# Inverse root of nine layer norms on ScalarE as exponential of a logarithm, and table loads at other places

## The chip, the cores and the metric

The kernel runs on one Trainium2 chip, on 8 cores at once. Each core takes 4 of the 32 sequences (64 tokens of 128 features each, 256 tokens in all) and exchanges nothing with the others. The metric is the device time in microseconds (us) of the slowest core. ScalarE evaluates functions such as exponential, square root or hyperbolic tangent from tables; an instruction `ACT_TABLE_LOAD` in its queue brings another set of tables in.

## The reference

Four layers, each an attention-like part and a feed-forward part, each fed by a layer norm without weights and added back to `x`:

```python
def _layernorm(x, axis=-1, eps=1e-05):
    m = jnp.mean(x, axis=axis, keepdims=True)
    v = jnp.var(x, axis=axis, keepdims=True)
    return (x - m) / jnp.sqrt(v + eps)
...
x = x + _L0_xattn_ref(_layernorm(x), ctx, ...)   # attention, 16 heads
x = x + _L0_ffn_ref(_layernorm(x), ...)          # low-rank feed-forward, gelu
x = x + _L1_xattn_ref(_layernorm(x), ctx, ...)   # LSTM over the 64 tokens, attends to ctx at each
x = x + _L1_ffn_ref(_layernorm(x), ...)          # 8 experts and a shared one
x = x + _L2_xattn_ref(_layernorm(x), ctx, ...)   # mLSTM, with a norm per head (eps 1e-6)
x = x + _L2_ffn_ref(_layernorm(x), ...)          # quantised feed-forward with a convolution
x = x + _L3_xattn_ref(ctx, ctx, _layernorm(x), mask, ...)   # attention at sampled places
x = x + _L3_ffn_ref(_layernorm(x), ...)          # 8 experts, the best 2 taken
```

## The kernel before

Activations lie transposed, 128 features on the partitions and tokens along the free axis. Each engine has one queue of instructions that run strictly in the order in which the program writes them; semaphores tie the queues together. The order is written out by hand: every stage is a Python generator for each engine that yields numbers of "units", and `side_by_side`, `merged` and `in_thirds` interleave the generators by these numbers.

The program has three parts. **The beginning**: norm 0 over all 256 tokens, projections and attention for the first quarter of the tokens, norm 1, a feed-forward, norm 2, each of the last two over 64 columns. **The LSTM**: 64 steps that depend on each other, and in their gaps the remaining tokens of layer 0 and, from the middle on, layers 1 to 2 for the first half of the tokens (`c == 0`). **The rest**: layers 1 to 3 for the second half (`c == 1`: stages `norm4`, `mix4`, `norm5`, `lstm5`, `heads5`, `norm6`, `ffn6`, `norm7`), which stand one behind the other; beside them `norm7` and the sampled attention `d7` of the first half; then `d7` of the second half, the last norm over all tokens (norm8 here) and the experts of layer 3 (`m8`).

Norms exist in two kinds. `lnc_*` serve the norms in the gaps of the LSTM and all of `c == 0`; they take the inverse root by Newton steps on GpSimd. `ln_*` serve nine norms: 0, 1 and 2 at the beginning, `norm4`, `norm5`, `heads5`, `norm6` and `norm7` for `c == 1`, and norm8. Such a norm is this chain: TensorE centres (`L160`), ScalarE squares (`L172`), TensorE averages the squares (`L164`), ScalarE takes the square root (`L174`), VectorE the reciprocal (`L177`) and multiplies (`L182`), and TensorE's next product reads that. Where `alone` is set (`norm7` and norm8) TensorE also has filler products (`l_fill`, `L811`) whose results nobody reads: one after the centring, three after the variance, and, behind a wait for `ln_std`, five more.

Between the norms of `c == 1` stand pieces of `d7` of the first half: TensorE spreads places (`L1870`), ScalarE takes an absolute value (`L1976`), VectorE turns it to weights (`L1939`), TensorE samples (`L1855`); ScalarE's `L1969` is the exponential of the scores. `L1057` and `L1182` are the experts' tanh, `L1565` to `L1568` the forget gate's logarithm in `lstm5`, `L1635` the first reduction of `ffn6`, `L1477` a product of `lstm5`. No table load is written in the program; loads are put ahead of the first instruction that needs another set.

## Time and profile before

| | us |
|---|---|
| median of 3 runs | 502.69 (501.71 to 504.16) |
| profiled execution, device time | 502.26 |
| its span on the slowest core (core 2) | 500.7 |
| spans of the other cores | 495.5 to 500.2 |
| busy in it: TensorE, VectorE, ScalarE | 389.4, 276.6, 165.4 |

The span runs from the first instruction to the last on a core. The profiled execution's time is 1.6 us more than its longest span, and lies within the spread of the runs. A row of the timeline gives the start, the length, the engine, the line, output and input, and in brackets how long the engine had been idle before it and what released it. Neighbouring instructions of one kind may be merged to one row (`x4`).

### The profile page before, as it was taken

Reading aid. Unit: us, or ns where it says so; the run is one execution under the profiler, and the core shown is the slowest. Engines: PE = TensorE matmul, PEld = TensorE weight load, DVE = VectorE, ACT = ScalarE, POOL = GpSimd, SP = SyncE. Lnnn points to the kernel's source line nnn. Section 1 sums busy time; section 2 is a strip of 40 time slices with the busy share of each in tenths; the row PEclk is TensorE's granted clock in tenths of the full one; section 3 lists DMA queues with packets and bytes.
Section 4 is the critical chain, followed back from the end, with each engine's and each line's share of the span. In section 5 each row is a group of like instructions: output and inputs, shape, how many; then the busy total and the mean of one; then the engine's idle time right before and its main releaser. Section 6 shows DMA issues by size and latency. Waiting matters only on the chain.

```text
span 500.7 us, 18271 instructions; the slowest of 8 cores (495.5 to 500.7 us)
## 1 busy us (share of the span) xinstructions
PE 389.4 (78%) x7780; PEld 261.7 (52%) x7780; DVE 276.6 (55%) x1066; ACT 165.4 (33%) x587; POOL 57.5 (11%) x183
## 2 busy tenths in 40 slices
PE   3476988787788888789989988886797865674797
PEld 2464455544545444566656544443686643452475
DVE  1321555656575566657755565665264456355754
ACT  2026253322434332323332233343215234352211
POOL 1540013322110001340012002000100000000000
PEclk9695599977899997979996679996578555977999
DMA  8200243342320000000000000000000000000000
GB/s 223 72 4 1 83 113 91 100 109 72 105 79 3 3 3 2 3 3 3 3 4 1 3 3 3 1 3 2 2 0 3 0 3 0 1 3 0 2 0 12
DMA packets 3825, 14.04 MB, mean 28 GB/s; under 512 B 544, under 2 KB 672, under 8 KB 3488
## 3 DMA queue, kind: packets, MB, share of 16 engines
q1 hardware_dynamic: 3744, 12.87, 9.1%
q8 instruction: 62, 1.02, 0.8%
q14 instruction: 19, 0.16, 0.1%
HBM read 12.73 MB, written 0.13 MB: 26 GB/s over the span
## 4 chain that ended last, share of the span: by engine, by line
PE 46%; DVE 27%; ACT 16%; issue 9%; DMA 2%; POOL 1%; POOLq 0%; SPq 0%; DVEq 0%
PE ps L817 5%; PE ps L811 4%; PE ps L828 4%; ACT l_p L882 4%; PE ps L848 4%; DVE l_uv L862 3%; DVE l_pt L871 3%; ACT l_tt L878 3%; PE ps L293 2%; DVE l_ct L864 2%; ACT l_tc L880 2%; DVE l_nmax L869 2%; DVE l_tt L863 2%; DVE l_hm L867 2%; DMA pack_attn<-in_attn 2%
## 5 line engine op out<-in xcount | busy, mean ns | idle before, releaser
L811 PE MATMUL ps<-l_fill 128*128 128x384 bf16 x222 | 55.9, 369 | 1.2 <-ACT ln_r L174 0.8
L828 PE MATMUL ps<-l_cq,l_hm 128*4 128x64 f32 x512 | 20.2, 234 | 24.2 <-DVE l_hm L867 24.0
L882 ACT ACTIVATE l_p<-ps,l_nmax 128x65 f32<-128x65 f32 x64 | 20.3, 317 | 53.4 <-DVE l_nmax L869 53.2
L862 DVE SCALAR_TENSOR_TENSOR l_uv<-l_tt 128x64 f32<-128x64 f32 x64 | 16.4, 256 | 35.8 <-ACT l_tt L878 35.7
L878 ACT ACTIVATE l_tt<-ps 128x96 f32<-128x96 f32 x64 | 16.1, 251 | 46.9 <-PE ps L817 46.2
L885 ACT ACTIVATE l_y<-ps,l_rcp 128x32 f32<-128x32 f32 x64 | 18.4, 288 | 39.6 <-PE ps L848 38.0
L817 PE MATMUL ps<-pack_lstm,l_attn 128*4 128x128 f32 x504 | 28.0, 298 | 2.8 <-DVE l_attn L874 1.4
L803 PE MATMUL ps<-pack_lstm,xn 128*4 128x128 f32 x512 | 29.2, 306 | 1.2 <-DVE xn L182 1.2
L811 PEld LDWEIGHTS ps<-l_fill 128*128 128x128 bf16 x222 | 20.0, 107 | 19.1 <-issue 11.0
L833 PE MATMUL ps<-pack_lstm,l_hm 128*32 128x128 f32 x512 | 29.2, 301 | 0.0
L870 DVE TENSOR_TENSOR l_ch<-l_cw,ps 128x256 f32<-128x256 f32 x64 | 27.0, 422 | 2.9 <-PE ps L833 2.8
L880 ACT ACTIVATE l_tc<-l_ct 128x4 f32<-128x4 f32 x64 | 13.2, 206 | 46.4 <-DVE l_ct L864 46.4
L838 PE MATMUL ps<-pack_lstm,l_hm 128*4 128x128 f32 x504 | 28.4, 299 | 0.0
L869 DVE TENSOR_REDUCE l_nmax<-ps 128x1 f32<-128x65 f32 x64 | 14.4, 225 | 23.5 <-PE ps L828 22.9
L874 DVE STREAM_TRANSPOSE l_attn<-l_y 128x32 f32<-128x32 f32 x64 | 13.5, 212 | 22.0 <-ACT l_y L885 21.4
L828 PEld LDWEIGHTS ps<-l_cq,l_hm 128*4 128x4 f32 x512 | 7.0, 84 | 34.1 <-DVE l_hm L867 33.2
L177 DVE RECIPROCAL ln_r<-ln_r 128x124 f32<-128x124 f32 (+3 forms) x9 | 9.3, 1031 | 28.1 <-ACT ln_r L174 28.1
L234 POOL TENSOR_SCALAR lnc_y<-lnc_v 64x2 int32<-64x2 int32 (+3 forms) x9 | 1.7, 187 | 199.5 <-DVE lnc_v L223 199.5
L848 PE MATMUL ps<-l_ch,l_pt 128*4 128x32 f32 x1024 | 20.2, 199 | 4.9 <-DVE l_pt L871 0.3
L841 PE MATMUL ps<-l_sum,pack_lstm 128*4 128x1 f32 x512 | 13.6, 165 | 12.2 <-ACT l_p L882 12.0
L841 PEld LDWEIGHTS ps<-l_sum,pack_lstm 128*4 128x4 f32 x512 | 7.2, 85 | 28.9 <-ACT l_p L882 26.8
L1976 ACT ACTIVATE shared<-ps,pack_mid 128x512 f32<-128x512 f32 x20 | 13.4, 686 | 13.5 <-PE ps L1870 13.3
(397 smaller groups left out, 867.0 us busy)
## 6 DMA issues: line engine op xcount, KB each, us to landing
pack_moe<-in_moe SPq DMA_DIRECT2D x16, 433.0 KB, 3.6
pack_lstm<-in_lstm SPq DMA_DIRECT2D x1, 1634.5 KB, 14.3
pack_attn<-in_attn SPq DMA_DIRECT2D x1, 1048.5 KB, 8.9
pack_mid<-in_mid SPq DMA_DIRECT2D x2, 485.5 KB, 3.5
pack_mid<-in_mid SPq DMA_DIRECT2D x2, 485.0 KB, 3.6
pack_first<-in_first SPq DMA_DIRECT2D x1, 448.0 KB, 4.0
pack_ffn<-in_ffn SPq DMA_DIRECT2D x1, 402.5 KB, 10.1
out_x<-pack_first SPq DMA_DIRECT2D x1, 128.0 KB, 1.9
```

The lines of the kernel that those rows point to most:

```text
L803: nc.tensor.matmul(g[32 * j:32 * j + B], xn[:, t:TOK:T], w_x[:, j, :], start=True, stop=False)
L811: nc.tensor.matmul(ps[:, SC, 128:128 + FILL], l_fill16[:, 0:128], l_fill16[:, 0:FILL], start=True, stop=True)
L817: mm = nc.tensor.matmul(g[32 * j:32 * j + B], l_attn[:, t - 1, 0:B], w_a[:, j, :], start=False, stop=True)
L828: mm = nc.tensor.matmul(score[32 * j:32 * j + B, 0:T], l_hm[:, cut(j, B)], l_cq[:, cut(j, T)], start=False, stop=True)
L833: mm = nc.tensor.matmul(hpart[t % 2][32 * b:32 * b + 32], l_h[:, b:b + 1].broadcast_to([128, 32]), v["wout_h"], start=True, stop=True)
L838: nc.tensor.matmul(g[32 * j:32 * j + B], l_h, w_h[:, j, :], start=False, stop=False)
L848: mm = nc.tensor.matmul(ctxt[t % 2][32 * j:32 * j + B], l_pt[:, 32 * k:32 * k + B], l_ch[:, k, cut(j, 32)], start=k == 0, stop=k == 1)
L862: nc.vector.scalar_tensor_tensor(l_uv[:, :, :], l_tt[:, 0:2, :], 1.0, l_tt[:, 2:5:2, :], ALU.add, ALU.mult).wait_op(l_tanh_ready, t + 1, G ...
L869: nc.vector.tensor_reduce(l_nmax[:, :], score, AX.X, ALU.max, negate=True).wait_op(l_scored, t + 1, GE).then_inc(l_max_ready, 1)
L870: nc.vector.tensor_tensor(l_ch[:, :, :], l_cw[:, :, :], spread(hpart[t % 2], 1, 2), ALU.add).wait_op(l_hp_ready, t + 1, GE).then_inc(l_ch_ ...
L878: nc.scalar.activation(l_tt[:, 0:3, :].rearrange("p a b -> p (a b)"), gates_of(t)[:, 0:96], ACT.Tanh, scale=0.5).wait_op(l_gates_ready, t ...
L882: nc.scalar.activation(l_p[:, :], score, ACT.Exp, bias=l_nmax[:, :], accum_out=l_sum[:, :]).wait_op(l_max_ready, t + 1, GE).then_inc(l_exp ...
```

## The change

The square root (`L174`) becomes a logarithm of variance plus epsilon, written to `ln_r`; a second ScalarE instruction, which waits for the first through the new semaphore `ln_log`, takes the exponential of -0.5 times that, in place, 128 partitions by the norm's columns, and only it raises `ln_std`. VectorE's reciprocal is gone and its multiply waits for `ln_std` itself. `table(function)` is a one-column ScalarE instruction of the given function, whose only use is that the set of that function is loaded there. It stands ahead of the square where `early` is false (norms 0, 1, 2, `norm7`, norm8), and by hand at three places for `c == 1`: at the start of the second half, after `mix4`, and after `norm6` (with Tanh).

```diff
+        def table(function):
+            at = next(tables)
+            nc.scalar.activation(table_of[:, at:at + 1], eps_ln[:, :], function)
+
-        def ln_scalar(act, h, n, cols, eps):
+        def ln_scalar(act, h, n, cols, eps, early=False):
             yield h
+            if not early:
+                table(ACT.Ln)
             nc.scalar.activation(ln_q[:, 0:cols], ps[:, LNB, 0:cols], ACT.Square).wait_op(ln_centred, n + 1, GE).then_inc(ln_squared, 1)
             yield h + 1
-            nc.scalar.activation(ln_r[:, 0:cols], ps[:, LNB, 256:256 + cols], ACT.Sqrt, bias=eps[:, :]).wait_op(ln_var, n + 1, GE).then_inc(ln_std, 1)
+            r = ln_r[:, 0:cols]
+            nc.scalar.activation(r, ps[:, LNB, 256:256 + cols], ACT.Ln, bias=eps[:, :]).wait_op(ln_var, n + 1, GE).then_inc(ln_log, 1)
+            nc.scalar.activation(r, r, ACT.Exp, scale=-0.5).wait_op(ln_log, next(ln_logs), GE).then_inc(ln_std, 1)
 
         def ln_vector(dve, n, cols, dst):
-            begin(nc.vector.reciprocal(ln_r[:, 0:cols], ln_r[:, 0:cols]).wait_op(ln_std, n + 1, GE))
             shape = list(dst.shape)
...
-            end(nc.vector.tensor_tensor(dst, c, r, ALU.mult)).then_inc(ln_done, 1)
+            nc.vector.tensor_tensor(dst, c, r, ALU.mult).wait_op(ln_std, n + 1, GE).then_inc(ln_done, 1)
...
-                return ln_scalar(act, u[stage]["at"], ln_index(c, which), cols, eps)
-
+                return ln_scalar(act, u[stage]["at"], ln_index(c, which), cols, eps, early=which < 4)
+
+            if c == 1:
+                table(ACT.Ln)
             yield from norm("norm4", 0, na, eps_ln)
             if c == 0:
                 yield from ms_scalar(act, u["mix4"])
             else:
                 yield from mx_scalar(act, u["mix4"]["at"], c)
+                table(ACT.Ln)
             yield from norm("norm5", 1, na, eps_ln)
             yield from l5_scalar(act, u["lstm5"], c)
             yield from norm("heads5", 2, na, eps_head)
             yield from norm("norm6", 3, na, eps_ln)
+            if c == 1:
+                table(ACT.Tanh)
             yield from b6_scalar(act, u["ffn6"], c)
```

The compiler's loads are not in the lists below. The compiled program before has 16 of them, the changed one 10: ahead of the first instruction; ahead of the gelu between norms 1 and 2 (`L527` of before), of norm 2's new Ln and of the first tanh of the LSTM; ahead of the three new Ln of the second half's start, of `mix4`'s end and of `norm7`; ahead of the first tanh of `mix4`; ahead of the new Tanh after `norm6`; and ahead of the tanh of `m8`. No load stands any more behind the square of a norm, ahead of `L1566` or ahead of `L1969`.

ScalarE's queue from the last tanh of `mix4` to the forget gate, before (`L172` and `L174` are `norm5`, `L1976` is `d7`):

```order
L1057 ACTIVATE mx_th<-ps 128x248 x2
L1976 ACTIVATE shared<-ps,pack_mid 128x512 x2
L172 ACTIVATE ln_q<-ps 128x124
L174 ACTIVATE ln_r<-ps,eps_ln 128x124
L1976 ACTIVATE shared<-ps,pack_mid 128x512
L1565 ACTIVATE l_fa<-l_gate 128x8
L1566 ACTIVATE l_fa<-l_fa 128x8
L1568 ACTIVATE l_fa<-l_fa 128x8
```

The same place in the changed kernel (`L176` is the one-column instruction, `L182` the square, `L185` the logarithm, `L186` the exponential; lines further down are the old ones plus 11):

```order
L1068 ACTIVATE mx_th<-ps 128x248 x2
L176 ACTIVATE table_of<-eps_ln 128x1
L1987 ACTIVATE shared<-ps,pack_mid 128x512 x2
L182 ACTIVATE ln_q<-ps 128x124
L185 ACTIVATE ln_r<-ps,eps_ln 128x124
L186 ACTIVATE ln_r<-ln_r 128x124
L1987 ACTIVATE shared<-ps,pack_mid 128x512
L1576 ACTIVATE l_fa<-l_gate 128x8
L1577 ACTIVATE l_fa<-l_fa 128x8
L1579 ACTIVATE l_fa<-l_fa 128x8
```

The new one-column instruction stands between the tanh and the two pieces of `d7`, and the exponential between the logarithm and the third piece.

ScalarE's queue at `norm6` and behind it, before (`L1966` and `L1969` are `d7`, `L1727` belongs to `ffn6`):

```order
L172 ACTIVATE ln_q<-ps 128x124
L174 ACTIVATE ln_r<-ps,eps_ln 128x124
L1976 ACTIVATE shared<-ps,pack_mid 128x512
L1966 COPY shared<-ps 128x320
L1969 ACTIVATE d_sc<-d_sc 128x40
L1727 COPY b_xqt<-ps 128x124
```

The same place in the changed kernel:

```order
L182 ACTIVATE ln_q<-ps 128x124
L185 ACTIVATE ln_r<-ps,eps_ln 128x124
L186 ACTIVATE ln_r<-ln_r 128x124
L176 ACTIVATE table_of<-eps_ln 128x1
L1987 ACTIVATE shared<-ps,pack_mid 128x512
L1977 COPY shared<-ps 128x320
L1980 ACTIVATE d_sc<-d_sc 128x40
L1738 COPY b_xqt<-ps 128x124
```

The one-column Tanh stands ahead of the piece of `d7` that before followed the square root directly.

VectorE's queue at the same place, before (`L1635` is the first row of `ffn6`):

```order
L1932 TENSOR_REDUCE d_ctok<-shared 128x64
L177 RECIPROCAL ln_r<-ln_r 128x124
L182 TENSOR_TENSOR b_xn<-ps,ln_r 128x124
L1939 TENSOR_SCALAR shared<-shared 128x512
L1635 TENSOR_REDUCE b_amax<-ps 62x2
L1637 TENSOR_SCALAR b_back<-b_amax 62x2
```

And in the changed kernel (`L193` is the multiply):

```order
L1943 TENSOR_REDUCE d_ctok<-shared 128x64
L193 TENSOR_TENSOR b_xn<-ps,ln_r 128x124
L1950 TENSOR_SCALAR shared<-shared 128x512
L1646 TENSOR_REDUCE b_amax<-ps 62x2
L1648 TENSOR_SCALAR b_back<-b_amax 62x2
```

Only the reciprocal is gone; VectorE's piece of `d7` (`L1939`, now `L1950`) still stands between the multiply and `ffn6`.

## Rows read from the trace of the kernel before

**Rows 1.** The page: its head, the granted clock in 40 slices, the chain by engine

```profile
span 500.7 us, 18271 instructions; the slowest of 8 cores (495.5 to 500.7 us)
...
PEclk9695599977899997979996679996578555977999
...
PE 46%; DVE 27%; ACT 16%; issue 9%; DMA 2%; POOL 1%; POOLq 0%; SPq 0%; DVEq 0%
```

**Rows 2.** Groups by line and shape, VectorE's reciprocal: count, busy us, mean ns, idle before

```profile
L177 DVE RECIPROCAL ln_r<-ln_r 128x124 f32<-128x124 f32 x4 | 3.7, 928 | 8.4 <-ACT ln_r L174 8.4
...
L177 DVE RECIPROCAL ln_r<-ln_r 128x256 f32<-128x256 f32 x2 | 3.5, 1753 | 11.0 <-ACT ln_r L174 11.0
...
L177 DVE RECIPROCAL ln_r<-ln_r 128x64 f32<-128x64 f32 x2 | 1.1, 554 | 6.2 <-ACT ln_r L174 6.2
```

**Rows 3.** The same view, ScalarE, two operations that touch SBUF alone

```profile
L880 ACT ACTIVATE l_tc<-l_ct 128x4 f32<-128x4 f32 x64 | 13.2, 206 | 46.4 <-DVE l_ct L864 46.4
...
L434 ACT ACTIVATE shared<-shared 128x512 f32<-128x512 f32 x4 | 2.5, 621 | 12.5 <-DVE shared L407 12.5
```

**Rows 4.** Timeline, norm 1, and the first tanh of the LSTM: start, length, what, idle before

```profile
37.81 0.69 PE L164 MATMUL ps<-ln_q,pack_first 128*128 128x64 f32 x2 [0.31 <-ACT ln_q L172]
39.07 0.31 ACT L174 ACTIVATE ln_r<-ps,eps_ln 128x64 f32<-128x64 f32 x1
...
49.78 0.25 ACT L878 ACTIVATE l_tt<-ps 128x96 f32<-128x96 f32 x1 [0.45 <-PE ps L805]
```

**Rows 5.** Timeline, norm4 of the second half

```profile
347.28 2.05 PE L1697 MATMUL ps<-b_hqt,pack_mid 128*128 128x128 f32 x8 [0.35 <-ACT b_hqt L1739]
...
350.20 0.29 DVE L1720 TENSOR_TENSOR pack_first<-ps,pack_first 128x128 f32<-128x128 f32 x1
```

**Rows 6.** Timeline, norm5 of the second half and what follows it

```profile
379.41 0.69 ACT L1976 ACTIVATE shared<-ps,pack_mid 128x512 f32<-128x512 f32 x1 [1.15 <-PE ps L1870]
...
381.94 0.48 PE L164 MATMUL ps<-ln_q,pack_first 128*128 128x124 f32 x2 [0.36 <-ACT ln_q L172]
...
383.20 0.36 ACT L174 ACTIVATE ln_r<-ps,eps_ln 128x124 f32<-128x124 f32 x1
...
388.05 0.60 PE L1477 MATMUL ps<-l_logf,pack_mid 128*128 128x8 f32 x2 [0.16 <-DVE l_logf L1522]
```

**Rows 7.** Timeline, heads5 and norm6 of the second half and what follows

```profile
405.58 0.79 PE L164 MATMUL ps<-ln_q,pack_mid 128*128 128x124 f32 x2 [0.36 <-ACT ln_q L172]
...
406.84 0.36 ACT L174 ACTIVATE ln_r<-ps,eps_head 128x124 f32<-128x124 f32 x1
...
410.14 0.79 PE L164 MATMUL ps<-ln_q,pack_first 128*128 128x124 f32 x2 [0.36 <-ACT ln_q L172]
...
410.97 0.36 ACT L174 ACTIVATE ln_r<-ps,eps_ln 128x124 f32<-128x124 f32 x1 [0.88 <-PE ps L164]
...
411.40 0.69 ACT L1976 ACTIVATE shared<-ps,pack_mid 128x512 f32<-128x512 f32 x1
...
412.53 0.42 DVE L1939 TENSOR_SCALAR shared<-shared 128x512 f32<-128x512 f32 x1
...
413.41 0.42 DVE L1635 TENSOR_REDUCE b_amax<-ps 62x2 f32<-62x256 f32 x1 [0.46 <-PE ps L1656]
...
416.48 1.28 ACT L1969 ACT_TABLE_LOAD   x1
...
416.88 0.20 DVE L1921 TENSOR_TENSOR d_sc<-d_sc,d_mx 128x40 f32<-128x40 f32 x1
```

**Rows 8.** Timeline, norm7 of the second half: the five fillers and their successor

```profile
435.06 0.97 PE L811 MATMUL ps<-l_fill 128*128 128x384 bf16 x5 [0.80 <-ACT ln_r L174]
...
436.28 0.49 PE L1829 MATMUL ps<-d_xn,pack_mid 128*128 128x128 f32 x2 [0.25 <-DVE d_xn L182]
```

**Rows 9.** Timeline, norm8 over all tokens: the variance product and the successor

```profile
461.60 1.22 PE L164 MATMUL ps<-ln_q,pack_first 128*128 128x256 f32 x2 [0.15 <-ACT ln_q L172]
...
465.73 0.58 PE L1073 MATMUL ps<-pack_moe,mx_xn 128*128 128x8 f32 x4 [0.95 <-DVE mx_xn L182]
```

More of the change, by code:

```diff
@@ L168, in ln_tensor @@
                 l_fill(5)
-        def ln_scalar(act, h, n, cols, eps):
+        ln_log, ln_logs = sem("ln_log"), itertools.count(1)
+        table_of = sb("table_of", [128, 16])
+        tables = itertools.count()
+        def table(function):
+            at = next(tables)
+            nc.scalar.activation(table_of[:, at:at + 1], eps_ln[:, :], function)
+        def ln_scalar(act, h, n, cols, eps, early=False):
             yield h
+            if not early:
+                table(ACT.Ln)
             nc.scalar.activation(ln_q[:, 0:cols], ps[:, LNB, 0:cols], ACT.Square).wait_op(ln_centred, n + 1, GE).then_inc(ln_squared, 1)
             yield h + 1
-            nc.scalar.activation(ln_r[:, 0:cols], ps[:, LNB, 256:256 + cols], ACT.Sqrt, bias=eps[:, :]).wait_op(ln_var, n + 1, GE).then_inc(ln_std, 1)
+            r = ln_r[:, 0:cols]
+            nc.scalar.activation(r, ps[:, LNB, 256:256 + cols], ACT.Ln, bias=eps[:, :]).wait_op(ln_var, n + 1, GE).then_inc(ln_log, 1)
+            nc.scalar.activation(r, r, ACT.Exp, scale=-0.5).wait_op(ln_log, next(ln_logs), GE).then_inc(ln_std, 1)
         def ln_vector(dve, n, cols, dst):
-            begin(nc.vector.reciprocal(ln_r[:, 0:cols], ln_r[:, 0:cols]).wait_op(ln_std, n + 1, GE))
             shape = list(dst.shape)
```

## The prediction

> **What bounds the kernel now.** I read the head and the chain of the page first, then the groups by line, then the timeline around each norm. TensorE, VectorE and ScalarE share the chain that ended last [rows 1]: the kernel is bound by latency, and an instruction counts where nobody has other work to do. In the LSTM the steps hang on each other and none of its instructions is touched, so what the beginning gains should arrive at the end whole. Behind the LSTM the norms of the second half are links of one chain, so the question at each of the nine norms is how much earlier TensorE's next product starts, and what is late there once the old delay is gone.
>
> **What is taken out.** VectorE's reciprocal is dear for its size: 0.55 us on 64 columns, 0.93 on 124, 1.75 on 256 [rows 2]. ScalarE's exponential takes its place. No row shows this one. Bounds from the nearest rows: not under 0.21 us (four columns, SBUF to SBUF), not over 0.36, what the square root takes on 124 columns with a bias and from PSUM [rows 3, 7]. Between 4 and 512 columns SBUF to SBUF [rows 3] a straight line gives 0.26 us for 64 columns, 0.30 for 124, 0.41 for 256, and I take these. An end of a row and the start of its dependent lie 0.04 us apart (variance product to root, 410.93 to 410.97 [rows 7]), and the chain keeps its number of hand-overs: root to reciprocal to multiply becomes logarithm to exponential to multiply. The logarithm is read as dear as the root: same operand forms. So the exchange is worth 0.29 us on 64 columns, 0.63 on 124, 1.34 on 256. With the exponential at its upper bound 0.06 less each.
>
> The second thing is the table load behind the square. It costs only what it lasts beyond the variance product, which runs beside it. Norm 1: the product ends at 38.50, the root starts at 39.07 [rows 4], so 0.53 us. `norm5`: 382.42 and 383.20, 0.74 [rows 6]. `heads5`: 406.37 and 406.84, 0.43 [rows 7]. `norm6` had no load, and on 256 columns (norm 0 and norm8) the product lasts 1.22 us and ends at 462.82 [rows 9], as late as the load: nothing.
>
> A load occupies 1.28 us in the trace [rows 7]. If anything had to come behind it before the next function, `heads5` would show it: load and root fit between the square's end, 0.06 us ahead of the variance product's start at 405.58, and 406.84 [rows 7], so 1.32 us is all that lies between. The Trainium skill, "ScalarE: Activation LUTs", section "What ACT_TABLE_LOAD costs", puts a switch at 1.28 us and a drain of about 1.38 on top. By it six switches fewer would be some 16 us of ScalarE's time, and each load gone from the chain worth twice as much; here the trace does not agree, and its 1.32 decides.
>
> **The norms one by one**, times from the start of the span.
>
> Norm 0: TensorE starts its projections with other data and waits longer for their weights than this norm takes. Nothing.
>
> Norm 1: 0.53 + 0.29 = 0.82 us. The load for the gelu moves with it, into the same idle time.
>
> Norm 2: the same shape, 0.82. But behind it ScalarE must load the tanh set before the LSTM's first step, and in the trace that load is done only 0.45 us ahead of its use [rows 4]. It starts 0.53 - 0.29 = 0.24 earlier, so 0.45 + 0.24 = 0.69 us is all that can come through.
>
> `norm4`: the load now runs during the centring. The multiply comes almost 2 us earlier, but next to it VectorE owes the addition `L1720`, for which TensorE's `L1697` must end: 349.33, where `L1720` started at 350.20 [rows 5]. From there TensorE's queue goes on. 350.20 - 349.37 = 0.83 us.
>
> `norm5`: 0.74 + 0.63 = 1.37. Against it stands the moved load. ScalarE was idle for 1.15 us before `L1976` at 379.41 [rows 6]; load (1.28) plus the one-column instruction (0.2, of which 0.1 overlaps its successor) need 1.4, so `L1976` is late by 0.25, VectorE's piece behind it and with that the addition that feeds `norm5` too. 1.12 left. Then the load ahead of `L1566` goes as well, another 1.28 on ScalarE. But TensorE had work nearly until `L1477`, idle for 0.16 us only [rows 6]: that is what comes through. 1.12 + 0.16 = 1.28 us.
>
> `heads5`: 0.43 + 0.63 = 1.06 us, nothing in the way.
>
> `norm6`: 0.63 by the exchange, 1.69 with `heads5`. Here a new wait appears. The exponential ends at 410.97 - 1.06 + 0.36 + 0.04 + 0.30 = 410.61. Now the Tanh set is loaded, to 411.91, the one-column instruction delays by 0.1, and `L1976`, which started at 411.40, starts at 412.01 and ends at 412.70. VectorE's `L1939` waits for it and stands ahead of `L1635`: it ends at 412.74 + 0.42 = 413.16, `L1635` starts at 413.20 where it stood at 413.41 [rows 7]. Of 1.69 us some 0.2 are left. In exchange the load at 416.48 is gone. `L1969`, which had to wait for its end at 417.76, now waits for VectorE's `L1921`, which ended at 417.08 [rows 7] and will at 416.87: it starts at 416.91, 0.86 us earlier, and the copy that feeds `ffn6` follows it. So `heads5`, `norm6` and both loads together: 0.86 us.
>
> `norm7`: by the pattern of `norm5` the logarithm comes 0.74 earlier, and the exponential adds 0.34 before `ln_std`, so `ln_std` comes 0.40 earlier. Behind `ln_std` the five fillers run for 0.97 us. They were hidden under reciprocal and multiply, with TensorE idle for 0.25 before `L1829` [rows 8]; under the multiply alone they no longer are. 0.40 + 0.25 = 0.65 us instead of 1.37.
>
> norm8: the root's place stays, `ln_std` comes 0.45 later, the fillers follow it. TensorE was idle for 0.95 us before `L1073` [rows 9]. 0.95 - 0.45 = 0.50 us instead of 1.34. The load behind it has time.
>
> Other loads stand in ScalarE's idle time. GpSimd, SP and its DMAs keep their order, the loads of weights move with the steps.
>
> The sum: 0.82 + 0.69 + 0.83 + 1.28 + 0.86 + 0.65 + 0.50 = 5.63, **5.6 us**. The span of 500.7 becomes 495.1, the profiled time of 502.26 becomes 496.7, and against the median, 0.43 above it, **497.1 us**.
>
> **Rivals.** *The caps don't bind.* If everything were on the path (0.82 twice, 1.91 at `norm4`, 1.37 and 1.28 at `norm5`, 1.06, 0.63, 0.65 at `L1969`, 1.37, 1.34) the sum is 11.3 us, 491.4. For it speaks only that rows on busy engines may be shifted by things I hold fixed; against it that each cap is a wait in the rows. Part of it, a cap or two off, is likelier: 494.
>
> *Less arrives.* TensorE's granted clock swings between about half and full [rows 1], and equal code takes other times: the variance product on 124 columns 0.48 us at 381.94 and 0.79 at 405.58 [rows 6, 7]; spans of the cores differ by 5.2 us with one program [rows 1]. If shorter gaps shift a rise or a fall of the clock by some steps, 3 to 5 us may be lost, on one core of eight: 500 to 502.
>
> *Slower: the last stage stays at the low clock.* From norm8 to the end, 35 us, the chain is mostly TensorE's, and the clock is at its upper level, 2.4 GHz, for nearly all of that [rows 1]. What is done before it rose, fillers and norm8's products, is now packed otherwise. At 1.2 GHz such work takes 0.79/0.48 = 1.65 times as long. To end over 0.5% slower, 5.6 + 2.5 = 8.1 us must be lost, so 8.1/0.65 = 12.5 us of the stage's work have to run at the lower level; with 16 us it is 505. For it: the clock was low in the stages before. Against it: the number of fillers is the same and TensorE's gaps get shorter.
>
> *The change doesn't do what it says.* If the logarithm were read from a set without an exponential, each of nine norms would load between the two: eight norms on the path (norm 0 is none), 8 x 1.28 = 10.2 us, less 5.6: 507. The compiled program has ten loads and none there, so this is all but excluded. The Trainium skill, "ScalarE activation tables: per-element evaluation and per-set limits", section "Table sets in the compiler and the runtime", says that loads are placed greedily for the longest run, with ties to the set of the highest index, which is how both functions come to share one set here.
>
> **How the numbers follow.** The forecast, 495 to 499: 0.62. Caps partly off, 492 to 495: 0.12. Less arrives, 499 to 502.7: 0.20. Slower by the clock: 0.05. Misplaced loads: 0.01. The range 493.5 to 501.0 leaves out about 2 in 10: most of what lies above, some below. A measurement of this kernel can tell about 0.5% from no change, so faster means under 500.2 and slower over 505.2: faster is the first two and a quarter of the third, 0.79; the same the rest of the third, 0.15; slower the last two, 0.06.
>
> **What would show it.** In the profile after: no `L177`; Exp rows of 0.3 us on 124 columns; the logarithm 0.04 us behind the variance product in every norm; no load behind a square. `L1976` behind the Tanh load, and VectorE idle for it, near 407 to 410 on the new axis; `L1969` without a load, released by VectorE; at `norm7` and norm8 the product behind the fillers without idle time. The LSTM as long as before. The prediction is wrong if an Exp row is near the reciprocal's length, if the LSTM's length changes by over 2 us, or if the last stage starts at the low clock.

## The result, and the profile after

The changed kernel takes 496.73 us (median of 4 runs, 495.79 to 498.2) beside 502.2 us for the kernel before in the same comparison. The ratio is 0.9885, 95% interval 0.9853 to 0.9918: faster by 5.8 us by the ratio (5.5 between the medians), where 5.6 were forecast. The time forecast was 497.1. The head of the page, the granted clock and the chain:

```profile
span 495.9 us, 18273 instructions; the slowest of 8 cores (491.1 to 495.9 us)
...
PEclk9985999977899997869996679996579555995789
...
PE 49%; DVE 25%; ACT 14%; issue 8%; DMA 2%; POOL 1%; POOLq 0%; SPq 0%; DVEq 0%
```

Beside [rows 1], VectorE and ScalarE gave up two points each of the chain and issue one; TensorE took three. The groups of ScalarE that now stand where [rows 2] stood (line, operation, shape, count, busy us, mean ns, idle before):

```profile
L176 ACT ACT_TABLE_LOAD x6 | 7.7, 1283 | 1.4 <-DVE eps_head L2336 1.3
...
L186 ACT ACTIVATE ln_r<-ln_r 128x124 f32<-128x124 f32 x4 | 1.2, 308 | 0.1
...
L186 ACT ACTIVATE ln_r<-ln_r 128x256 f32<-128x256 f32 x2 | 0.8, 417 | 0.1
...
L186 ACT ACTIVATE ln_r<-ln_r 128x64 f32<-128x64 f32 x2 | 0.5, 258 | 0.1
```

The exponential takes 0.26, 0.31 and 0.42 us where the prediction drew a line through 0.26, 0.30 and 0.41. The reciprocal (`L177`) is gone.

Norm 1 and the end of norm 2, timeline of the slowest core (core 5), the rows that answer to [rows 4]:

```profile
38.19 0.31 ACT L185 ACTIVATE ln_r<-ps,eps_ln 128x64 f32<-128x64 f32 x1 [0.78 <-PE ps L164]
38.54 0.26 ACT L186 ACTIVATE ln_r<-ln_r 128x64 f32<-128x64 f32 x1
38.81 1.28 ACT L538 ACT_TABLE_LOAD   x1
...
46.62 1.28 ACT L889 ACT_TABLE_LOAD   x1
...
47.91 0.25 ACT L889 ACTIVATE l_tt<-ps 128x96 f32<-128x96 f32 x1
```

The logarithm waits for the variance product, no longer for a load. The first tanh of the LSTM stands directly behind its load, with no idle time: that is the cap set for norm 2.

`norm4` on the same core, beside [rows 5], and `norm5` on core 2, beside [rows 6]:

```profile
344.12 2.05 PE L1708 MATMUL ps<-b_hqt,pack_mid 128*128 128x128 f32 x8 [0.35 <-ACT b_hqt L1750]
...
346.20 0.29 DVE L1731 TENSOR_TENSOR pack_first<-ps,pack_first 128x128 f32<-128x128 f32 x1 [1.30 <-PE ps L1708]
```

```profile
374.78 1.28 ACT L176 ACT_TABLE_LOAD   x1
...
376.18 0.67 ACT L1987 ACTIVATE shared<-ps,pack_mid 128x512 f32<-128x512 f32 x1
...
379.22 0.36 ACT L185 ACTIVATE ln_r<-ps,eps_ln 128x124 f32<-128x124 f32 x1 [0.58 <-PE ps L164]
```

VectorE's addition (`L1731`) now follows the end of the product, after 1.30 us of idle time: the cap of `norm4`. The piece of `d7` (`L1987`) follows the moved load as was worked out.

`norm6`, core 2, beside [rows 7]:

```profile
405.92 0.31 ACT L186 ACTIVATE ln_r<-ln_r 128x124 f32<-128x124 f32 x1
...
406.24 1.28 ACT L176 ACT_TABLE_LOAD   x1
...
407.54 0.20 ACT L176 ACTIVATE table_of<-eps_ln 128x1 f32<-128x1 f32 x1
407.64 0.67 ACT L1987 ACTIVATE shared<-ps,pack_mid 128x512 f32<-128x512 f32 x1
...
408.35 0.43 DVE L1950 TENSOR_SCALAR shared<-shared 128x512 f32<-128x512 f32 x1 [1.80 <-ACT shared L1987]
408.69 0.41 DVE L1646 TENSOR_REDUCE b_amax<-ps 62x2 f32<-62x256 f32 x1
...
412.38 0.24 ACT L1980 ACTIVATE d_sc<-d_sc 128x40 f32<-128x40 f32 x1 [0.66 <-DVE d_sc L1932]
```

This is the new wait that was forecast: VectorE is idle for 1.80 us until `d7`'s absolute value, which the Tanh load holds up, and `ffn6`'s reduction stands behind it. `L1980` needs no load and is released by VectorE. Between the end of the exponential (406.23) and the next instruction lies 1.31 us with the load in it. The Trainium skill, "ScalarE: Activation LUTs", section "What ACT_TABLE_LOAD costs", has a drain of about 1.38 us on top of the load at every switch; this trace does not agree with it: the 1.31 us are the load and next to nothing else.

`norm7` and norm8, core 2, beside [rows 8, 9]:

```profile
429.35 0.97 PE L822 MATMUL ps<-l_fill 128*128 128x384 bf16 x5 [0.40 <-ACT ln_r L186]
430.16 0.38 PE L1840 MATMUL ps<-d_xn,pack_mid 128*128 128x128 f32 x2
```

```profile
454.73 1.22 PE L164 MATMUL ps<-ln_q,pack_first 128*128 128x256 f32 x2 [0.15 <-ACT ln_q L182]
455.74 3.07 PE L822 MATMUL ps<-l_fill 128*128 128x384 bf16 x8
...
458.61 0.75 PE L1084 MATMUL ps<-pack_moe,mx_xn 128*128 128x8 f32 x4
```

The products behind the fillers have no idle time in front of them: the fillers now set their start, at both norms. At norm8 the eight fillers behind the variance product need 3.07 us here and 2.17 in the trace of before; the clock is lower here.

**By stage.** Marks that every core's trace has are the first or last start of an instruction: the first and last tanh of the LSTM, the first and last of `mix4`, the last forget gate, and so on. The table gives the mean of the 8 cores between two marks, from the profiled executions; "after" has two, the second from a later repetition. The last column sums the prediction's terms for that stretch.

| stretch (us) | before | after | after again | worked out |
|---|---|---|---|---|
| start to the LSTM's first tanh (norms 1, 2) | 49.19 | 47.65 | 47.59 | -1.51 |
| the LSTM | 287.50 | 287.93 | 287.54 | 0 |
| to `mix4`'s first tanh (`norm4`) | 13.68 | 12.84 | 12.85 | -0.83 |
| `mix4` | 24.64 | 24.30 | 24.10 | 0 |
| to the forget gate (`norm5`) | 7.94 | 6.88 | 6.82 | -1.12 |
| `lstm5` | 11.68 | 10.96 | 10.06 | -0.16 |
| to the copy for `ffn6` (`heads5`, `norm6`) | 20.40 | 19.44 | 19.49 | -0.86 |
| rest of `ffn6`, to behind `norm7` | 19.51 | 18.79 | 18.29 | -0.65 |
| `d7` of the second half | 21.18 | 20.65 | 20.90 | 0 |
| to `m8`'s first tanh (norm8) | 9.10 | 8.89 | 8.43 | -0.50 |
| `m8` to the end | 33.28 | 35.21 | 35.65 | 0 |
| whole span, mean of cores | 498.1 | 493.5 | 491.7 | -5.63 |

The stretches that hold a norm came out within 0.1 us of the sum up to `norm6`. Beside them stand changes in stretches where nothing was edited or little was due: `lstm5` up to 1.6 us shorter, `mix4` and `d7` 0.3 to 0.5, `m8` 1.9 to 2.4 longer.

The first stretch alone proves little, as it holds some 36 us ahead of norm 1 that no edit touches and that differ from one execution to the next: 35.0 to 36.1 us on the mean of the cores, over all kernels. Cut at the centring products, norm 1 to norm 2 takes 9.20 us before and 8.20 and 8.19 after (1.0 us, where 0.82 was worked out, with up to 0.8 us between the cores of one execution); norm 2 to the first tanh takes 4.30 us before and 3.61 after, on every core of three executions: the 0.69 that were worked out.

**The last stage.** Granted clock of core 2 in windows of 5 us (busy time of five engines with counts, then the clock, as a share of 2.4 GHz), before:

```profile
470.00:475.00 5.00, 3.63 (x19) 1.90 (x17) 3.62 (x21) 0.69 (x2) 0.00 (x0) 1.00 0.00 2
475.00:480.00 5.00, 4.30 (x20) 3.26 (x20) 3.62 (x8) 0.60 (x1) 0.00 (x0) 1.00 0.00 0
```

and after:

```profile
465.00:470.00 5.00, 2.70 (x13) 1.30 (x14) 3.48 (x15) 0.53 (x2) 0.00 (x0) 0.93 0.00 2
470.00:475.00 5.00, 5.00 (x17) 3.73 (x16) 2.27 (x4) 0.60 (x1) 0.00 (x0) 0.72 0.01 2
```

`m8` has two gaps in TensorE's work while VectorE picks the experts and hands on their weights. Before, the eight products behind them ran at the upper level, after at the lower one (1.2 GHz) on five of eight cores:

```profile
476.08 1.99 PE L1087 MATMUL ps<-mx_xw,pack_moe 128*128 128x256 f32 x8 [0.46 <-DVE mx_xw L1143]
```

```profile
469.47 3.60 PE L1098 MATMUL ps<-mx_xw,pack_moe 128*128 128x256 f32 x8 [0.46 <-DVE mx_xw L1154]
```

The first row is of before, the second of after: 1.99 and 3.60 us for the same eight products.

They also start later behind the first tanh of `m8`, by 0.35 us on every core that enters `m8` at the upper level: 8.76 us before, 9.11 after. VectorE's copy of the weights is what is late. Before (first two rows) it starts 0.10 us after the product that it reads, after (last two) 0.46, and TensorE's second gap grows with it from 0.23 to 0.59 us:

```profile
474.68 0.41 DVE L1165 CAST mx_wrow<-ps 24x256 bf16<-24x256 f32 x1 [0.52 <-PE ps L1118]
475.24 0.37 PE L1105 MATMUL ps<-mx_wrow,mx_pick 24*128 24x256 bf16 x2 [0.23 <-DVE mx_wrow L1165]
```

```profile
468.07 0.41 DVE L1176 CAST mx_wrow<-ps 24x256 bf16<-24x256 f32 x1 [0.88 <-PE ps L1129]
468.63 0.37 PE L1116 MATMUL ps<-mx_wrow,mx_pick 24*128 24x256 bf16 x2 [0.59 <-DVE mx_wrow L1176]
```

The delay is 0.10 to 0.11 us on all 16 cores of the kernel before and the one with the loads alone, and 0.46 to 0.48 on all 96 cores of the twelve executions of kernels with the exchange. VectorE's wait for the product had ended 0.4 us before the copy began. Its queue is nine instructions shorter there, the nine reciprocals; why that makes the copy late no run shows.

### The profile page after: what moved, and what is told of

It reads as the page before. It is cut to its first block, busy times and chain, and to the rows that moved or that the text cites. A ratio compares the mean times of both kernels' runs of the same rounds, so it can differ in the third digit from the quotient of the medians.

```text
span 495.9 us, 18273 instructions; the slowest of 8 cores (491.1 to 495.9 us)
## 1 busy us (share of the span) xinstructions
PE 391.8 (79%) x7780; PEld 264.3 (53%) x7780; DVE 267.1 (54%) x1057; ACT 162.1 (33%) x598; POOL 56.8 (11%) x183
## 4 chain that ended last, share of the span: by engine, by line
PE 49%; DVE 25%; ACT 14%; issue 8%; DMA 2%; POOL 1%; POOLq 0%; SPq 0%; DVEq 0%
PE ps L828 5%; PE ps L822 5%; PE ps L839 4%; PE ps L859 4%; ACT l_p L893 4%; DVE l_uv L873 3%; DVE l_pt L882 3%; ACT l_tt L889 3%; PE ps L304 2%; DVE l_ct L875 2%; ACT l_tc L891 2%; DVE l_tt L874 2%; DVE l_nmax L880 2%; PE ps L1098 2%; DVE l_hm L878 2%
## 5 line engine op out<-in xcount | busy, mean ns | idle before, releaser
L880 DVE TENSOR_REDUCE l_nmax<-ps 128x1 f32<-128x65 f32 x64 | 14.4, 225 | 23.3 <-PE ps L839 22.8
L828 PEld LDWEIGHTS ps<-pack_lstm,l_attn 128*4 128x4 f32 x504 | 7.0, 84 | 19.5 <-DVE l_attn L885 17.6
L859 PEld LDWEIGHTS ps<-l_ch,l_pt 128*4 128x4 f32 x1024 | 11.4, 88 | 11.0 <-DVE l_pt L882 11.0
```

Of the source, the lines that this page charges most:

```text
L828: mm = nc.tensor.matmul(g[32 * j:32 * j + B], l_attn[:, t - 1, 0:B], w_a[:, j, :], start=False, stop=True)
L859: mm = nc.tensor.matmul(ctxt[t % 2][32 * j:32 * j + B], l_pt[:, 32 * k:32 * k + B], l_ch[:, k, cut(j, 32)], start=k == 0, stop=k == 1)
L880: nc.vector.tensor_reduce(l_nmax[:, :], score, AX.X, ALU.max, negate=True).wait_op(l_scored, t + 1, GE).then_inc(l_max_ready, 1)
```

## The experiments

All kernels compute the whole function; filler products are read by nobody. "Mean of cores" is the mean span over the eight cores and the runs that the ratio uses, beside that of before in the same comparison; it is steadier than the slowest core. The gain by the ratio, in us, is one minus the ratio times the median of before in that comparison (501.4 to 503.0).

| kernel | ratio (95%) | mean of cores, before it |
|---|---|---|
| after, again | 0.9879 (0.9854 to 0.9904) | 491.8, 498.3 |
| exchange alone | 0.9948 (0.992 to 0.9976) | 494.1, 497.7 |
| exchange alone, again | 0.9947 (0.9916 to 0.9979) | 494.9, 498.7 |
| loads alone | 0.9882 (0.9844 to 0.9919) | 492.2, 497.7 |
| no Tanh load | 0.9823 (0.9775 to 0.9871) | 489.0, 497.7 |
| no Tanh load, again | 0.9854 (0.9815 to 0.9894) | 489.9, 498.5 |
| no five fillers | 0.9867 (0.9823 to 0.9912) | 490.4, 497.7 |
| fillers in `m8`'s gap | 0.9852 (0.9822 to 0.9882) | 488.9, 498.3 |
| fillers in `m8`'s gap, again | 0.981 (0.9794 to 0.9826) | 488.8, 498.5 |
| five fillers without the wait | 0.9835 (0.9812 to 0.9858) | 488.7, 498.3 |
| both of these | 0.9812 (0.979 to 0.9834) | 488.3, 498.3 |
| both, and fillers in `heads5`, `norm6` | 0.9816 (0.9796 to 0.9836) | 488.6, 498.5 |

### The two halves of the change

**Exchange alone**: the added `table()` calls go, the compiler places the loads.

```diff
-            if not early:
-                table(ACT.Ln)
...
-            if c == 1:
-                table(ACT.Ln)
...
-                table(ACT.Ln)
...
-            if c == 1:
-                table(ACT.Tanh)
```

> The exchange alone: logarithm and exponential on ScalarE, no reciprocal, but none of the one-column instructions, so that a load stands again behind the square in norm 2, norm4 (behind the copy), norm5 and norm7, and none between norm6 and the tanh of ffn6. By my sum, on the rows of before: norm 1 0.82, norm 2 0.16 (the tanh load behind it becomes the bound), norm4 0.70, norm5 0.79, heads5 + norm6 + the load ahead of L1969 2.34 (no Tanh load stands in the way), norm7 -0.09, norm8 0.50: 5.2 us faster than before, within 0.5 of the changed kernel. In its trace L1976's successor in the queue follows the exponential of norm6 at once. The rival, that the moved loads carry most of the gain, expects under 3 us.

**Loads alone**: square root and reciprocal stay, the one-column instruction loads Sqrt.

```diff
+            if not early:
+                table(ACT.Sqrt)
...
+            if c == 1:
+                table(ACT.Sqrt)
...
+                table(ACT.Sqrt)
...
+            if c == 1:
+                table(ACT.Tanh)
...
-                return ln_scalar(act, u[stage]["at"], ln_index(c, which), cols, eps)
+                return ln_scalar(act, u[stage]["at"], ln_index(c, which), cols, eps, early=which in (0, 1))
```

> The other part alone: square root and reciprocal as before, one-column instructions with the square root at the changed kernel's places (also ahead of heads5 and norm6, since the exponentials between need another set), the Tanh behind norm6. By my sum: norm 1 0.53, norm 2 0.53, norm4 0.83, norm5 0.49, heads5 + norm6 + L1969 0.54, norm7 0.74, norm8 0: 3.7 us faster than before. The two parts alone add up to more than the whole (5.2 + 3.7 against 5.6) because both run into the same bounds at norm4, norm6 and norm7. The rival, that the moved loads carry most, expects 5.

The exchange gave 2.6 us by the ratio (3.6 on the mean of cores) instead of 5.2, the loads 5.9 (5.5) instead of 3.7. Neither total is explained by the edits alone; the loads gain 0.65 us ahead of norm 1, 0.6 in `mix4` and 0.4 in `d7` too, where nothing was edited, and 0.5 more than worked out at `norm7`. So the totals of the halves don't test the working; the stages do. From norm 2 to the first tanh the exchange alone takes 4.15 us and the loads alone 3.76, on every core, against 4.30 before: 0.15 and 0.54, where 0.16 and 0.53 were worked out. From `norm4` to `norm6` both came within 0.2 us of it (means of the cores):

| stretch (us) | before | exchange | exchange again | loads |
|---|---|---|---|---|
| `norm4` | 13.68 | 13.10 | 13.05 | 12.83 |
| `norm5` | 7.94 | 7.44 | 7.49 | 7.49 |
| `heads5`, `norm6` | 20.40 | 18.05 | 18.06 | 19.70 |
| last part of `ffn6`, `norm7` | 13.45 | 14.55 | 14.60 | 12.20 |
| norm8 | 9.10 | 8.34 | 8.50 | 9.09 |
| `m8` | 33.28 | 33.83 | 34.02 | 33.31 |

The exchange takes 2.35 us off `heads5` and `norm6` where the whole change takes 0.96, because it has no Tanh load ahead of `d7`'s piece (2.34 were worked out for that case). It loses 1.1 at `norm7`, where nothing or a little was due. Core 4 of the exchange alone, timeline at `norm7`:

```profile
424.84 0.79 PE L164 MATMUL ps<-ln_q,pack_first 128*128 128x128 f32 x2
...
426.95 1.76 PE L820 MATMUL ps<-l_fill 128*128 128x384 bf16 x5 [0.36 <-ACT ln_r L184]
...
428.50 0.63 PE L1838 MATMUL ps<-d_xn,pack_mid 128*128 128x128 f32 x2
```

The five fillers take 1.76 us and not 0.97, and hold up their successor. The windows of that core show the clock back at the lower level right after a short rise, while on core 2 of the changed kernel it stayed up:

```profile
418.00:421.00 3.00, 1.14 (x8) 0.52 (x5) 1.80 (x5) 0.54 (x1) 0.00 (x0) 1.00 0.00 0
421.00:424.00 3.00, 2.34 (x9) 2.10 (x10) 0.29 (x1) 0.04 (x1) 0.00 (x0) 0.50 0.00 0
```

```profile
422.00:425.00 3.00, 1.30 (x9) 0.62 (x6) 2.08 (x7) 0.19 (x1) 0.00 (x0) 1.00 0.00 0
425.00:428.00 3.00, 1.78 (x12) 1.31 (x12) 0.29 (x1) 2.16 (x4) 0.00 (x0) 1.00 0.00 0
```

**The exchange again** asked whether that is chance.

> The exchange of reciprocal for exponential alone, once more. The first time it gave 2.6 us by the ratio where 5.2 were worked out, while its stages up to norm6 gained what they should; the rest of the loss lay in norm7's stretch (1.1 us longer than before, with TensorE's clock low there on most cores) and in the last stage (0.5 longer). Theory: the steps' gains are there again (heads5 and norm6 together 2.3 us shorter than before, norm4 and norm5 0.6 to 0.7 and 0.6), and what is lost behind them by the clock depends on the run, so that the ratio is 0.988 to 0.995, with norm7's stretch anywhere from 12.4 to 14.6 us on a core. Rival: with this timing the clock is low at norm7 always; then the stretch is 14.5 us again on the mean of the cores and the ratio 0.9948 again, within 0.002.

It is not: the rival held. The ratio is the same to 0.0001 (0.9947, 0.9948), and `norm7`'s stretch is 14.60 us on the mean, with 14.1 or more on seven cores of eight (six of eight the first time, one of eight before). With this timing the clock is low there nearly always.

**The changed kernel again**, on one chip with kernels below:

> The changed kernel again, beside the next three, so that all are compared on the same chip. From the first trace of it: stage by stage (median of the cores) as before, and in the last stage, first tanh of m8 to the end, 33.6 us on some cores and 35 to 37 on others, where TensorE's granted clock falls for a while. If that was chance of one execution, the last stage takes 33.3 to 33.7 us on nearly all cores as in the kernel before; if it belongs to the changed timing, again on about half of them.

Mean of cores 6.5 us shorter than before, ratio 0.9879: the result stands.

### The Tanh load

```diff
-            if c == 1:
-                table(ACT.Tanh)
```

> The changed kernel without the one-column Tanh behind norm6; the compiler then puts that load ahead of the tanh of ffn6, where ScalarE idles for 1.45 us. My theory, that this load holds up VectorE's piece of d7 and with it ffn6: the first reduction of ffn6 starts 1.3 to 1.5 us earlier relative to norm6's exponential, and 1.3 us come through to the end: 7 us faster than before. The rival, that TensorE's work on d7 bounds ffn6 anyway and the delay was harmless: as the changed kernel, 5.6, within 0.3.

> The kernel without the Tanh load behind norm6 again, beside the same with more fillers around the routing, on one chip. What is asked: whether its last stage (first tanh of m8 to the end) is longer than 33.7 us on about half of the cores again, as in the first execution (35.4 us in the mean of the cores, 36.6 to 36.8 on four), and what it then takes in whole: 8 us less than before, as it did.

The stretch of `heads5` and `norm6` took 18.06 and 18.10 us on the mean of the cores, against 19.44 with the load: 1.4 us. Core 2 of the first of these kernels:

```profile
401.09 0.67 ACT L1987 ACTIVATE shared<-ps,pack_mid 128x512 f32<-128x512 f32 x1
...
401.79 0.43 DVE L1950 TENSOR_SCALAR shared<-shared 128x512 f32<-128x512 f32 x1 [0.29 <-ACT shared L1987]
402.29 0.42 DVE L1646 TENSOR_REDUCE b_amax<-ps 62x2 f32<-62x256 f32 x1
```

VectorE waits 0.29 us instead of 1.80. No load stands ahead of the absolute value, the copy or `L1980`'s exponential in this trace, so a load of another set had no reason to stand here; it now stands ahead of the tanh of `ffn6`, and the stretch up to that tanh takes 6.04 us with it and 6.05 without. The ratio went from 0.9885 and 0.9879 to 0.9823 and 0.9854, 1.3 to 3.1 us by the numbers as they stand, but with intervals that overlap: what the load costs is read from the stretch, 18.1 us on every core without it and 19.4 to 19.6 with it.

### The last stage

More fillers in `m8`'s gap, on top of the kernel without the Tanh load:

```diff
-            l_fill(6)
+            l_fill(12)
...
-            l_fill(2)
+            l_fill(4)
...
+            l_fill(2)
```

> The kernel without the Tanh load behind norm6, with 10 more filler products in TensorE's gaps around the routing of m8 (12 instead of 6 ahead of the turned weights, 4 instead of 2 and 2 more around the spreading). Theory: the clock falls in the last stage on some cores because TensorE idles there for 1.25 and 0.6 us; then the last stage takes 33.4 to 33.9 us on all cores, which had 36.6 to 36.8 on three of them without these fillers, and the mean over the cores drops by 1 us or more against the kernel without the Tanh load. Rival: the fall comes from what lies before (norm8 and the end of d7) and only shows here; then as many cores have it as before, and the fillers cost up to 0.5 us.

> The same with 10 more fillers around the routing of m8, again. Its last stage took 33.6 to 33.9 us on all eight cores, 1.8 us less in the mean than without them, but the whole, mean of all executions and cores, was no shorter (488.9 against 489.0 us). If those fillers do hold the clock, the last stage is again at 33.6 us on all cores and the whole is at least 0.8 us shorter than the kernel beside it, in the mean of the cores; if the whole is the same once more while the last stage is cured, the gain is lost in the spread of the earlier stages, or the one profiled execution without them was not typical.

`m8` took 33.64 and 33.65 us on the mean, 33.6 to 33.9 on each of 16 cores, where without the added fillers it took 35.40 and 35.54. In the four executions that have them (with both kernels below) no core of 32 was over 34.1. The windows of core 2 of the second:

```profile
460.00:465.00 5.00, 4.34 (x25) 2.19 (x24) 3.37 (x19) 0.69 (x2) 0.00 (x0) 1.00 0.00 0
465.00:470.00 5.00, 4.97 (x23) 3.54 (x22) 3.40 (x7) 0.60 (x1) 0.00 (x0) 1.00 0.00 2
```

So with these gaps filled the clock doesn't fall. Which of the two matters is open, as the edit closes both: on core 2 of the first of these kernels they went from 1.25 and 0.58 us to 0.29 and 0.26. The gaps don't decide alone, either. The eight executions with the exchange and without these fillers have the same second gap on all of their 64 cores and the same first one on 56, and the clock fell on 35. What came before sorts them. Where the granted clock had risen 3.0 to 2.4 us before the first tanh of `m8` it stayed up (22 of 22 cores); where it had risen 2.0 to 1.2 us before, it fell (21 of 21); where it rose behind the tanh, it fell on 14 of 21. With the fillers it stayed up on all 11 cores that had it rise 2.0 to 1.2 us before. In the kernel before and with the loads alone it had risen 3.9 to 2.3 us before on all 16 cores, so they don't tell whether the fall needs the longer second gap. The whole time tells it less plainly: on one chip 488.8 against 489.9 on the mean of cores, ratios 0.981 and 0.9854 with intervals that just overlap; against the first run without the Tanh load there is no gain to see (488.9 and 489.0).

### The fillers of `norm7` and norm8

**None behind the norm**:

```diff
-                pe.wait_ge(ln_std, n + 1)
-                l_fill(5)
```

> The changed kernel without the wait for ln_std and the five filler products behind it in norm7 and norm8. If these fillers are only in the way, as my steps say: 0.7 us less between exponential and next product in norm7 and 0.8 in norm8, 1.5 us faster than the changed kernel, clock unchanged. The rival, that they hold or raise TensorE's clock: the granted clock in the stages behind (sampled attention of the second half, last experts) is lower than in the changed kernel, and 2 us or more are lost there, so that it is no faster or slower than the changed kernel.

At `norm7` four cores stayed at the upper level and took 11.3 to 11.8 us, less than the 11.7 to 12.2 of the changed kernel there; the other four took 13.6 to 13.8, against one or two cores of eight with fillers (14.4 to 14.5). The mean is 12.62 beside 12.75 and 12.20. Core 2 without the five:

```profile
421.00 0.49 PE L164 MATMUL ps<-ln_q,pack_first 128*128 128x128 f32 x2 [0.20 <-ACT ln_q L180]
...
422.61 0.49 PE L1838 MATMUL ps<-d_xn,pack_mid 128*128 128x128 f32 x2 [0.64 <-DVE d_xn L191]
```

From the variance product's end to the successor 1.12 us pass, with the fillers 1.70 (427.97 + 0.49 to 430.16 on core 2 of the changed kernel): they cost 0.58 where the clock is up. Taking them away also left more cores at the lower level in that stretch (four of eight in one execution, against three of 16), which pays for it. At norm8, where 0.8 us were expected, the stretch took 8.76 us on the mean, between the 8.89 and 8.43 of the changed kernel. The ratio, 0.9867, can't be told from the changed kernel's 0.9885 and 0.9879: the 1.5 us expected didn't arrive, and neither did the rival's loss of 2 us behind.

**Five without the wait**, in place of three, the wait and five (again without the Tanh load):

```diff
-                l_fill(3)
-                pe.wait_ge(ln_std, n + 1)
                 l_fill(5)
```

> The kernel without the Tanh load behind norm6, and in norm7 and norm8 five fillers behind the variance product without the wait for ln_std, instead of three, the wait and five. They fill about the time of logarithm, exponential and multiply (0.37 + 0.31 + 0.29 us and hand-overs in norm7, at 0.16 to 0.33 us for a filler). Theory of my steps: 0.6 us less in norm7 and 0.5 to 0.8 less in norm8 than without the Tanh load alone, so about 1.2 us faster, mean of the cores. Rival (fillers are needed for the clock): the stage behind norm7 gets longer by more than that on cores where the clock falls earlier.

**Both**, this edit and the gap's fillers:

> Both of these together: no Tanh load, five fillers without the wait, more fillers around the routing. If both theories hold 2 to 3 us faster than without the Tanh load alone, 10 to 11 us faster than before; if the rivals hold, no faster than it.

`norm7`'s stretch took 11.93 and 11.64 us, where it took 12.43 and 12.02 with only the Tanh load gone, and norm8's 8.41 and 8.46, where it took 9.18 and 8.95: 0.1 to 0.8 us less for the 0.6 expected, and 0.5 to 0.8. With both, the ratio is 0.9812, beside 0.9879 for the changed kernel on the same chip, with intervals apart: this version beats both kernels, by 9.4 us against before (492.61 us median). Against the kernel without the Tanh load, where 2 to 3 us were expected of the two edits, it is 0.5 and 2.1 us by the ratios, on other chips and with intervals that overlap.

**Fillers in `heads5` and `norm6` too**, where the clock was low in every other kernel:

```diff
-                     alone=which == 4)
+                     alone={2: 2, 3: 2, 4: True}.get(which, False))
```

> The fastest so far (no Tanh load, five fillers without the wait, more around the routing) and in heads5 and norm6 one filler behind the centring and two behind the variance product. TensorE's clock is at its lower level in this stretch in every trace so far. Theory: TensorE's gaps in the norms keep it there; then with fillers the granted clock between the forget gate and the tanh of ffn6 rises on some cores and the stretch of 18.1 us becomes shorter by 1 us or more there. Rival: the clock stays low, a filler at the lower level takes 0.33 us and delays the pieces of d7 behind it, and the stretch becomes 0 to 1 us longer.

The clock did rise within the stretch, to a mean of 0.59 to 0.68 over it where it is 0.50 in every other kernel, as the theory had it; but the stretch became shorter by only 0.3 to 0.5 us on five cores and longer by 0.1 to 0.3 on three (mean 17.94 us instead of 18.06). The ratio is 0.9816: no gain that can be told.

## Why the prediction was right, and where it was not

**Norms 1 and 2** (1.51): 1.54 and 1.60 on the mean of cores. Norm 2's 0.69 is shown on every core, and the cap at the first tanh is in the rows; norm 1 gave 1.0 for 0.82, with a spread of the cores as large as the term.

**`norm4`** (0.83): 0.84 and 0.83. The loads alone give 0.85 as well: the addition is late for either half, so the halves do not add there.

**`norm5`** (1.12 to the forget gate): 1.06 and 1.12. The 0.16 of `L1477` came where the clock fell as early as before (core 2: 11.68 to 11.52 us), but on the mean `lstm5` got 0.72 and 1.62 us shorter. On core 1 it took 9.5 us with the clock at 1.00 up to 386.8 us, on core 2 11.5 with 0.50 from 380.6 on. TensorE's work there was counted at the duration that it had before; where the upper level lasts longer, up to 2.2 us come through. With the loads alone, where the load ahead of the forget gate still stands, `lstm5` took 11.7 us on every core, though the upper level lasted longer there too: it takes the missing load and the clock.

**`heads5`, `norm6`, loads** (0.86): 0.96 and 0.91. That the Tanh load eats most of the gain is shown by taking it away.

**`norm7`** (0.65): the mean, 0.70 and 1.25, mixes cores. On core 2, from the variance product's end to `L1840`, 1.70 us stand against 2.51: 0.81. The logarithm and `ln_std` come as worked out. This term of the sum was too small by 0.16: the successor starts 0.81 us after the fillers' start (429.35 to 430.16), before their modelled end at 0.97, while the idle time of 0.25 in [rows 8] counts from that end. The Trainium skill, "Perfetto Trace Analysis", section "Tensor Engine Instruction (MATMUL, LD_WEIGHTS)", says that the profiler estimates the end of a matmul; these rows agree, by 0.16 us. Distances between starts, 1.22 and 0.81, would have given the right term.

**norm8** (0.50): the mean, 0.21 and 0.67, hides three cases. The step took the fillers at the old clock. From the variance product's end to `L1084` before needed 2.91 us; core 2 of after needs 2.66 with the fillers partly at the lower level, a gain of 0.25, and a core with the clock up (core 6) 1.91, a gain of 1.00. On cores 0 and 5 the stretch got longer, 10.1 us beside 9.1.

**`m8`** (0): 1.93 and 2.37 us lost. 0.35 of it is the late copy of the weights, which comes on every core. The rest is the rival of the last stage, weaker than it was drawn. It was to take 12.5 us of low clock from norm8 on; what happened is a fall in `m8`'s gaps, behind which some products take 3.60 us for 1.99. Its sign, a last stage that starts at the low clock, showed on cores 0 and 5 of the first execution, where the first four experts' products took 1.91 us and not 1.03, and on none of the second. The prediction held that shorter gaps on TensorE speak against it; in `m8` one gap became longer, by 0.35 us. (The rival's own sum has a slip: 12.5 us of such work give its 505.2, and 16 us give 507.5, not 505.)

So the total came out right to 0.4 us by luck, with two errors in it that cancel: some 1.5 to 3 us more than worked out in `lstm5`, `mix4`, `norm7` and `d7`, on the cores where the clock stayed up longer, and some 2 lost in `m8`. The rival "less arrives by the clock" named that size and gave it a chance of 0.20. The exchange alone shows that it can decide: 5.2 us worked out, 2.6 and 2.7 measured. The steps of norm 2, `norm4`, `norm5`, `heads5` and `norm6` were confirmed by stage. "Caps don't bind" is out: the caps of norm 2 and `norm4` stand in the rows.

**What stays open.** Why the clock falls at these places with one timing and not with another: in `m8` the moment of the last rise sorts the cores, but no run shows why it does, or what the fall needs at `norm7`. On core 4 of the exchange alone and core 2 of the changed kernel, TensorE was about equally quiet in the first of the two windows (1.14 and 1.30 of 3 us), and yet the clock stayed up only on the second. The LSTM's length differs between the cores of one execution of the kernel before by 4.6 us (285.1 to 289.7), which covers differences of 1 us in the whole. The 0.35 us by which `m8` is longer in every kernel with the exchange, also where the clock is up (33.6 beside 33.3), lie in front of one copy of VectorE's, as shown above; what holds that copy up is not shown.

## What to carry to other kernels

Cost an exchange of instructions at each place by what is late next there; terms found so held to 0.1 us from norm 2 to `norm6`, and missed by 0.2 us and more at the places where TensorE's fillers or its clock set the pace. A table load written by hand belongs where the engine behind it is idle in its whole queue: placed ahead of an instruction that others wait for, it took back 1.4 of 2.3 us, though that instruction needed no table. And after a change of timing look at TensorE's clock in every stage behind it, on every core: in `m8` ten more filler products took back 1.8 us of that stage on the mean of the cores, though the whole time shows a gain in only one of two comparisons.

## What the runs showed of the hardware

- The granted clock can fall in a place where equal code kept it: ahead of the product with the experts' weights of the tokens TensorE was idle for 1.26 us in the trace of before and for 1.25 us after (first and second row), with the clock at 1.00 in the windows of before and at 0.93, then 0.72 after. The next gap did grow, from 0.23 to 0.59 us. No core of eight fell in the kernel before and in the loads alone, five and six of eight in the changed kernel, with both gaps the same on its cores that fell and on those that did not. What sorts the cores is when the clock had last risen (3.0 to 2.4 us before the first tanh of `m8`: 22 of 22 stayed up; 2.0 to 1.2 us: 21 of 21 fell).
- An instruction can start later though its wait ends in time: VectorE's copy of the weights began 0.46 to 0.48 us after its input on 96 cores of 96 with nine instructions fewer in the queue, and 0.10 to 0.11 us after it on 16 of 16 with them.
- A place where the clock is low can be a property of the program: with the exchange alone 13 of 16 cores took 14.1 us or more at `norm7`, with the changed kernel 3 of 16.
- An exponential in place from SBUF to SBUF takes 0.26, 0.31 and 0.42 us on 64, 124 and 256 columns, VectorE's reciprocal 0.55, 0.93 and 1.75: on 256 columns ScalarE needs a quarter of the time.
- A table load costs 1.28 us and next to nothing around it: 1.31 us from the end of the instruction ahead to the start of the one behind.

The two rows, on core 2 of either kernel:

```profile
474.31 0.27 PE L1118 MATMUL ps<-mx_ident,mx_wtok 128*24 128x128 bf16 x2 [1.26 <-DVE mx_wtok L1361]
```

```profile
467.34 0.27 PE L1129 MATMUL ps<-mx_ident,mx_wtok 128*24 128x128 bf16 x2 [1.25 <-DVE mx_wtok L1372]
```
